# Attention scores from 32-row tiles, one exponential for two heads

## The edit

The keys stay in `kstack`, 32 rows a head and all 2,048 columns, and `kz` is dropped, with its memsets on GpSimd and its twelve copies by DMA. A score matmul reads the 32 rows of its head alone, of the keys and of the queries; the two heads of a pair stand in different rows and write different halves of a PSUM pair. The maxima keep `pair[0]` and `pair[1]` in turn. The exponentials have `pair[2]`: before, one head had one half of it and the next head the other; now both heads fill both halves, and one instruction takes the exponential of 128x1024. The probabilities are held in 6 buffers of 1,024 columns, not 12 of 512. The masks of both heads are added behind both score matmuls.

```diff
-PEXP = 12
+PEXP = 6
@@ exp_tiles
-            for h0 in range(0, R, hs) for kt in range(TB * qb + TB) for r in range(hs)]
+            for h0 in range(0, R, hs) for kt in range(TB * qb + TB) for r in range(0, hs, 2)]
@@ attention_plan
-            plan.append(("exp", s, 2 * i))
+            plan.append(("exp", s, i))
...
-            plan.append(("exp", s, 2 * i + 1))
@@ sync_stage1
-                if it == ("kT", 0, 0):
...
-                        sp.dma_start(kz[HP * r:HP * (r + 1), g0:G, r, B * b:B * (b + 1)],
-                                     kstack[HP * r:HP * (r + 1), g0:G, :]).then_inc(S["kz_loaded"], 16)
@@ gpsimd_stage1
-                nc.gpsimd.memset(kz[:, :, :, B * b:B * (b + 1)].bitcast(U32), 0).then_inc(S["zeroed"], 1)
@@ scalar_stage1
-                    nc.scalar.activation(pexp[n % PEXP][:, c0:B], pair[2][:, n % 2, c0:B], ACT.Exp,
+                    nc.scalar.activation(pexp[n % PEXP][:, :, c0:B], pair[2][:, :, c0:B], ACT.Exp,
@@ tensor_stage1, max
                     for j in range(2):
-                        m = mm(ps[:, j, 0:w], qt[s % 2][:, P * t:P * (t + 1)], kz[:, g, 2 * pr + j, B * c:B * c + w],
+                        rows = slice(HP * (2 * pr + j), HP * (2 * pr + j + 1))
+                        m = mm(ps[:, j, 0:w], qt[s % 2][rows, P * t:P * (t + 1)], kstack[rows, g, B * c:B * c + w],
                                start=True, stop=not diag)
-                        if diag:
-                            m = mm(ps[:, j, w - P:w], ident_b[:], mask_q[:], start=False, stop=True)
+                    for j in range(2 if diag else 0):
+                        m = mm(ps[:, j, w - P:w], ident_b[:], mask_q[:], start=False, stop=True)
@@ tensor_stage1, exp
-                    if n >= 2:
-                        pe.wait_ge(S["exp_done"], n - 1)
-                    ps = pair[2][:, n % 2, c0:B]
+                    if n:
+                        pe.wait_ge(S["exp_done"], n)
+                    ps = pair[2]
                     diag = kt >= TB * qb
-                    m = mm(ps, kz[:, g, r, P * kt:P * (kt + 1)], qmt[(s + half) % 2][:, c0:B],
-                           start=True, stop=not diag)
-                    if diag:
-                        m = mm(ps[:, 0:P], ident_b[:], mask_k[:], start=False, stop=True)
+                    for j in range(2):
+                        rows = slice(HP * (r + j), HP * (r + j + 1))
+                        m = mm(ps[:, j, c0:B], kstack[rows, g, P * kt:P * (kt + 1)], qmt[(s + half) % 2][rows, c0:B],
+                               start=True, stop=not diag)
+                    for j in range(2 if diag else 0):
+                        m = mm(ps[:, j, c0:c0 + P], ident_b[:], mask_k[:], start=False, stop=True)
@@ tensor_stage1, pv
-                    for k, (kt, r, c0) in enumerate(tiles):
-                        m = mm(o_ps[HP * r:HP * (r + 1), c0:B], v[:, kt, HP * g:HP * (g + 1)],
-                               pexp[(n + k) % PEXP][:, c0:B], start=(kt == 0), stop=(kt == TB * qb + TB - 1))
+                    for k, (kt, r0, c0) in enumerate(tiles):
+                        for r in (r0, r0 + 1):
+                            m = mm(o_ps[HP * r:HP * (r + 1), c0:B], v[:, kt, HP * g:HP * (g + 1)],
+                                   pexp[(n + k) % PEXP][:, r - r0, c0:B],
+                                   start=(kt == 0), stop=(kt == TB * qb + TB - 1))
```

More of the change, by code:

```diff
@@ L130, in attention_plan @@
         qb, g = divmod(s, G)
-        n = len(exp_tiles(s)) // 2
+        n = len(exp_tiles(s))
         side = {}
@@ L325, in sandwich_kernel @@
     pv_no = index_of(plan1, ("pv",))
-    pv_of = [pv_no[("pv", s, i // heads_at_once(s))] for s in range(NS) for i in range(len(exp_tiles(s)))]
+    pv_of = [pv_no[("pv", s, 2 * i // heads_at_once(s))] for s in range(NS) for i in range(len(exp_tiles(s)))]
     end_no = index_of(plan1, ("max_end",))
@@ L398, in sandwich_kernel @@
         ktok = sb(r2, "ktok", [P, TB, G * R * HP], BF16)
-        kstack = sb(r2, "kstack", [P, G, B], BF16)
+        kstack = sb(r2, "kstack", [P, G, T], BF16)
         qkv = sb(r2, "qkv", [P, TB, NQKV], BF16)
@@ L418, in sandwich_kernel @@
         wo = sb(r2, "wo", [P, KC, D], BF16)
-        kz = sb(r2, "kz", [P, G, R, T], BF16)
-        xn_tile = lambda b, t: (xn[:, t, :] if b == 0 else
-                                kz[:, b - 1, t // 2, B * (NB - 1) + D * (t % 2):B * (NB - 1) + D * (t % 2 + 1)])
+        xn_later = sb(r2, "xn_later", [P, NB - 1, TB, D], BF16)
+        xn_tile = lambda b, t: xn[:, t, :] if b == 0 else xn_later[:, b - 1, t, :]
         qtok = [sb(r2, f"qtok{i}", [P, TB, G * R * HP], BF16) for i in range(2)]
         v = sb(r2, "v", [P, NT, G * HP], BF16)
-        pexp = [sb(r2, f"pexp{i}", [P, B], BF16) for i in range(PEXP)]
+        pexp = [sb(r2, f"pexp{i}", [P, 2, B], BF16) for i in range(PEXP)]
         qt = [sb(r2, f"qt{i}", [P, B], BF16) for i in range(2)]
@@ L440, in sandwich_kernel @@
                 "ld_13_0 ld_13_1 ld_13_2 ld_13_3 ld_2 "
-                "padded zeroed "
+                "padded "
                 "ve_ready sd_ready rs_ready "
                 "xn_ready roped "
-                "kz_first kz_loaded "
                 "max_full max_read exp_full exp_done "
@@ L488, in sync_stage1 @@
             for it in plan1:
-                if it == ("kT", 0, 0):
[L491 to L502, removed]
-                        sp.dma_start(kz[HP * r:HP * (r + 1), g0:G, r, B * b:B * (b + 1)],
-                                     kstack[HP * r:HP * (r + 1), g0:G, :]).then_inc(S["kz_loaded"], 16)
-                elif it[0] == "prep13":
+                if it[0] == "prep13":
                     j = it[1]
@@ L565, in gpsimd_stage1 @@
         def gpsimd_stage1(pool, link):
[L566 to L569, removed]
-                nc.gpsimd.memset(kz[:, :, :, B * b:B * (b + 1)].bitcast(U32), 0).then_inc(S["zeroed"], 1)
-                pool.wait_ge(S["zeroed"], b + 1)
             link(nc.gpsimd.memset(half[:], 0.5))
@@ L598, in gpsimd_stage1 @@
                         pool.wait_ge(S["padded"], 1)
-                        zero_block(0)
                         link(nc.gpsimd.memset(minus_half[:], -0.5))
-                        zero_block(1)
+                        nc.gpsimd.memset(qtok[1][:].bitcast(U32), 0).then_inc(S["padded"], 1)
+                        pool.wait_ge(S["padded"], 2)
                 elif it[0] == "rope" and it[1] >= 2:
-                    if it[1:] == (NB - 1, 0):
-                        pool.wait_ge(S["misc_full"], misc_no[("xT", NB - 1)] + 1)
-                        zero_block(NB - 1)
                     rope(pool, link, *it[1:])
-                elif it == ("qT", 3):
-                    zero_block(2)
                 elif it[0] == "decay":
@@ L799, in scalar_stage1 @@
                     b, h = it[1:]
[L800 to L803, removed]
+                    cp(kstack[:, 2 * h:2 * h + 2, B * b:B * (b + 1)], misc_bf_of(it)).then_inc(S["misc_drained"], 1)
                 elif kind == "qT":
@@ L907, in tensor_stage1 @@
                         pe.wait_ge(S["misc_drained"], misc_no[("qT", s)] + 1)
[L908 to L911, removed]
+                        pe.wait_ge(S["misc_drained"], misc_no[("kT", qb, g // 2)] + 1)
                     n = max_no[it]
@@ L926, in tensor_stage1 @@
                     kt, r, c0 = exp_tiles(s)[i]
-                    n = exp_no[it]
                     half = r // heads_at_once(s)
@@ L930, in tensor_stage1 @@
                         pe.wait_ge(S["misc_drained"], misc_no[("qmT", s, half)] + 1)
-                    if n >= 2:
-                        pe.wait_ge(S["exp_done"], n - 1)
-                    ps = pair[2][:, n % 2, c0:B]
+                    n = exp_no[it]
+                    if n:
+                        pe.wait_ge(S["exp_done"], n)
+                    ps = pair[2]
                     diag = kt >= TB * qb
-                    m = mm(ps, kz[:, g, r, P * kt:P * (kt + 1)], qmt[(s + half) % 2][:, c0:B],
-                           start=True, stop=not diag)
-                    if diag:
-                        m = mm(ps[:, 0:P], ident_b[:], mask_k[:], start=False, stop=True)
+                    for j in range(2):
[4 more added lines that the diff above has]
+                        m = mm(ps[:, j, c0:c0 + P], ident_b[:], mask_k[:], start=False, stop=True)
                     m.then_inc(S["exp_full"], 1)
@@ L943, in tensor_stage1 @@
                     hs = heads_at_once(s)
-                    tiles = exp_tiles(s)[hs * j:hs * (j + 1)]
-                    n = exp_no[("exp", s, hs * j)]
-                    pe.wait_ge(S["exp_done"], n + hs)
+                    tiles = exp_tiles(s)[hs // 2 * j:hs // 2 * (j + 1)]
+                    n = exp_no[("exp", s, hs // 2 * j)]
+                    pe.wait_ge(S["exp_done"], n + hs // 2)
                     if j == 0 and s:
                         pe.wait_ge(S["o_evac"], s)
-                    for k, (kt, r, c0) in enumerate(tiles):
```

(4 more changed lines are left out.)

## The program it belongs to

```python
q = x @ Wq + bq ; k = x @ Wk + bk ; v = x @ Wv + bv      # then rotary embedding of q and k
attn = einsum('bikgd,bjkd->bkgij', qg, k) * scale         # g: 4 query heads to a key head
attn = where(causal, attn, finfo.min)
p = softmax(attn.astype(float32), axis=-1).astype(bf16)
out = einsum('bkgij,bjkd->bikgd', p, v)
return out @ Wo
```

## The kernel as it stood

| | |
|---|---|
| time, median of 3 (range) | 945.74 us (943.51 to 946.23) |
| span of the profiled execution | 941.2 us |
| PE, DVE, ACT, POOL busy | 823.2, 631.3, 557.7, 406.3 us |
| exponentials L821 | x640, 322.5 us busy, first 46.2 us, last 498.9 us |
| maxima L742 | x320, 327.4 us busy, first 36.3 us, last 466.8 us |
| chain that ended last | PE 54%, DVE 27%, ACT 8% |

### Profiler output for the unedited kernel

One profiled execution on the slowest core, in us unless ns is written; L12 is line 12 of the kernel. 1 busy time (PEld: TensorE's weight loads), 2 busy tenths in 40 slices (PEclk: granted clock), 3 DMA queues, 4 the chain that ended last, 5 costly groups with the idle time before them and its releaser, 6 DMA issues.

```text
span 941.2 us, 13347 instructions
## 1 busy us (share of the span) xinstructions
PE 823.2 (87%) x4689; PEld 515.4 (55%) x4740; DVE 631.3 (67%) x1150; ACT 557.7 (59%) x1047; POOL 406.3 (43%) x445
## 2 busy tenths in 40 slices
PE   1477799889888989999988998989989999999994
PEld 0244344434333333433325876768768778778883
DVE  7877888888888989999704566576774474462211
ACT  1156498769878779899895455545533443443322
POOL 6101759105930304000002566357656665756763
PEclk9689899999999999999999999999999999999998
DMA  3001000200001000000000000013111011011000
GB/s 96 23 1 24 13 34 1 68 1 1 3 22 46 1 1 1 25 22 1 1 1 1 23 23 24 21 59 108 60 46 45 23 46 46 23 46 45 23 0 22
DMA packets 20306, 25.18 MB, mean 27 GB/s; under 512 B 2800, under 2 KB 18672, under 8 KB 19216
## 3 DMA queue, kind: packets, MB, share of 16 engines
q1 hardware_dynamic: 20240, 24.34, 8.2%
HBM read 20.07 MB, written 2.16 MB: 24 GB/s over the span
## 4 chain that ended last, share of the span: by engine, by line
PE 54%; DVE 27%; ACT 8%; issue 6%; POOL 4%; DMA 1%; SPq 0%; ACTq 0%; POOLq 0%; DVEq 0%
DVE pmax L742 12%; PE pair L935 10%; PE pair L918 8%; PE pair L1426 4%; PE pair L1427 4%; PE pair L1428 4%; PE tail L950 3%; PE pair L1389 3%; ACT pexp L821 3%; PE pair L1390 3%; PE pair L1391 3%; PE pair L1420 2%; PE pair L1421 2%; DVE dtmp L692 1%; POOL act L1136 1%
## 5 line engine op out<-in xcount | busy, mean ns | idle before, releaser
L821 ACT ACTIVATE pexp<-pair 128x512 bf16<-128x512 f32 (+3 forms) x640 | 322.5, 534 | 80.8 <-PE pair L938 55.0
L742 DVE TENSOR_REDUCE pmax<-pair 128x2 f32<-128x1024 f32 (+3 forms) x320 | 327.4, 1060 | 57.1 <-PE pair L918 36.9
L935 PE MATMUL pair<-qmt,kz 128*128 128x512 bf16 (+3 forms) x611 | 212.0, 355 | 14.9 <-ACT pexp L821 8.3
L918 PE MATMUL pair<-kz,qt 128*128 128x512 bf16 (+3 forms) x618 | 177.2, 357 | 34.0 <-DVE pmax L742 25.5
L1263 DVE TENSOR_TENSOR act<-act,pair 128x512 f32<-128x512 f32 x96 | 65.8, 686 | 189.5 <-ACT act L1176 189.4
L1107 POOL TENSOR_TENSOR hid<-act,hid 128x512 fp32r<-128x512 f32 x96 | 125.5, 1308 | 136.3 <-ACT hid L1148 136.3
L1148 ACT ACTIVATE hid<-act 128x512 fp32r<-128x512 f32 x96 | 60.5, 630 | 142.9 <-POOL act L1136 120.6
L935 PEld LDWEIGHTS pair<-qmt,kz 128*128 128x128 bf16 x640 | 62.4, 98 | 128.6 <-ACT pexp L821 93.1
L640 POOL TENSOR_TENSOR sdb<-veb,half 128x4 bf16<-128x4 bf16 x12 | 12.4, 1032 | 225.1 <-DVE veb L684 225.1
L1136 POOL TENSOR_TENSOR act<-act,wb 128x512 f32<-128x512 f32 x64 | 88.4, 1381 | 46.7 <-DVE act L1263 46.7
L918 PEld LDWEIGHTS pair<-kz,qt 128*128 128x128 bf16 x640 | 58.6, 100 | 80.0 <-DVE pmax L742 45.1
(11 more groups left out here) (199 smaller groups left out, 1390.7 us busy)
## 6 DMA issues: line engine op xcount, KB each, us to landing
wb<-router_rows SPq DMA_DIRECT2D x8, 1024.0 KB, 4.6
stage<-in_wg SPq DMA_DIRECT2D x8, 256.0 KB, 2.7
stage<-in_wu SPq DMA_DIRECT2D x8, 256.0 KB, 3.0
stage<-in_wd SPq DMA_DIRECT2D x8, 256.0 KB, 5.1
out_x<-x SPq DMA_DIRECT2D x4, 512.0 KB, 2.9
kz<-kstack SPq DMA_DIRECT2D x12, 128.0 KB, 2.4
x<-in_x SPq DMA_DIRECT2D x4, 256.0 KB, 3.3
stage<-in_w1t SPq DMA_DIRECT2D x2, 512.0 KB, 4.0
```

The source lines that it names most:

```text
L742: nc.vector.tensor_reduce(pmax[s % 2][:, R * t + 2 * pr:R * t + 2 * pr + 2, c], pair[max_no[it] % 2][:, :, 0:w], AX.X, ALU.max).then_inc(S ...
L821: nc.scalar.activation(pexp[n % PEXP][:, c0:B], pair[2][:, n % 2, c0:B], ACT.Exp, scale=DH ** -0.5).then_inc(S["exp_done"], 1)
L918: m = mm(ps[:, j, 0:w], qt[s % 2][:, P * t:P * (t + 1)], kz[:, g, 2 * pr + j, B * c:B * c + w], start=True, stop=not diag)
L935: m = mm(ps, kz[:, g, r, P * kt:P * (kt + 1)], qmt[(s + half) % 2][:, c0:B], start=True, stop=not diag)
```

## A guess before measuring

ACT's exponentials and its waits for PE were to set the attention's pace: 288 us plus 160 of waits give 448, plus 13 and 8, less 3, 466 us against 453 before. Forecast 958 us, range 932 to 982.

## Timing with the edit

New time over old: 1.150, so slower.

The changed kernel takes 1,087.8 us (median of 4, 1,082.0 to 1,090.8) against 945.1 us before: a ratio of 1.150, 95% interval 1.147 to 1.154. That is 143 us slower, far outside the range.

What follows compares the result with a forecast made beforehand.

Steps and rivals of the forecast that it cites:

- the loss lies in the attention: Attention stage, about 36 to 500 us: loss in the last two quarters, the rest of the kernel unchanged; slower given chance 0.68.
- The exponential's own time: ACT in the attention: 1.03 us for 1,024 columns against 1.2, all 320 pairs about 288 us.
- two 32-row matmuls run at once: Score matmuls on PE: two 32-row ones were assumed to run together, as four 32-column ones do in 0.40 us.
- TensorE's time for scores therefore falls by about half: PE in the attention: about half of its time for scores removed if two 32-row matmuls run at once.
- For a matmul of 0.39 us: At each pair's exponential ACT waits for PE's release, a 0.39 us matmul, its second half and the way back.
- a wait of 0.5 us a pair: ACT's wait before each exponential with one buffer: about 0.5 us, 320 times, 160 us in all.
- ACT's other work would fall into the waits: Attention: most of ACT's 40 us of other work falls into the gaps between exponentials; 13 us added.
- 8 for TensorE being elsewhere: Attention: 8 us added for PE being in a transpose or a maximum when ACT frees the buffer.
- The sum: Span of the exponentials in the attention: 466 us forecast, against 453 before the change.
- the early blocks of queries stay about even: Early strips of the attention: about as long as before, with the loss in the last two quarters.
- A start earlier by 3 us: Start of the kernel: dropping the zeroed copy of the keys with its stores takes 3 us off.
- The rival: Attention: a 0.4 us gap hides all ACT's other work, span 416 to 425 us, kernel 915 to 925; faster 0.25.

## Afterwards

### Why the prediction was wrong

The main cause, outright: the change does two things that each cost more than it saves. One PSUM buffer for the exponentials of both heads makes ScalarE (ACT) and TensorE (PE) take turns, and score matmuls on 32 rows leave TensorE at the lower of its two clock levels. With the single buffer alone, matmuls of full height (128 rows) and mostly at the full clock, the kernel took 1,053.5 us, 107 more than before. With the 32 rows alone and the two buffers kept it took 1,107.4 us, 161 more, with TensorE 92 to 94% busy from 200 to 500 us and its 512-column score matmuls at about 600 ns and not 390. Both together take 1,087.8 us, 143 more. The costs do not add. A likely reason is that with both heads in one turn two 32-row matmuls run at once: TensorE's busy time for a 512-column score matmul of the exponentials was 0.30 us there, and 0.51 with the 32 rows alone.

Step by step:

- **That the loss lies in the attention, and that the kernel gets slower: right.** The last exponential starts at 640.5 us and not at 498.9. What follows it took 447.5 us, and 442.3 before.
- **The exponential's own time: right.** Forecast 1.03 us for 1,024 columns and 288 us in all; measured 1.023 and 286.4 us.
- **That two 32-row matmuls run at once: right.** A pair lasts 0.61 us, one 0.60.
- **That TensorE's time for scores therefore falls by about half: wrong.** Before, the score matmuls kept it busy for 212.0 and 177.2 us with 4% of their records missing; after, for 173.4 and 173.9 us. What the pairing saves, the lower clock level takes back.
- **"For a matmul of 0.39 us", and from it a wait of 0.5 us a pair: wrong, the first step that failed.** The duration was taken from full-height matmuls at the full clock. In the changed kernel it was about 0.60 us for 888 of the 896 full-width score matmuls, so the wait was 0.70 us in a full pair (two heads, 512 queries each) without masks and 1.03 with them. The waits before exponentials were forecast at 160 us, and measured at 226.6. Where the clock was up, in the run with the maxima back at full height, the wait was 0.48 us: the chain of the estimate held, its duration did not.
- **That ACT's other work would fall into the waits, with 13 us left over and 8 for TensorE being elsewhere: wrong, the second step that failed, and no smaller.** From the first exponential's start to the last one's end there are 601 us; 286.4 are exponentials and 226.6 waits before them, and 88 are left, where the forecast had 21. About 48 us of those are ACT's other work (its busy time less the exponentials) and about 40 are waits of its own, of which there were 11 before. Each of these copies needs a result of TensorE, most of them transposes, that stands in TensorE's ordered queue, and that queue stands still while it waits for ACT to free the buffer. In the run with the single buffer alone about 70 us were left, and in the run with the maxima back at full height 76. These sums come from the traces; no run took the term apart.
- **The sum: 466 us for the stretch of the exponentials, measured 601.** Some 67 of the 135 us between them are the waits before exponentials, and some 67 ACT's other work with its own waits. A right duration of the matmul alone would not have saved the forecast: with the clock mostly up, in the run with the maxima at full height, the kernel still took 1,026.3 us, above the range of 932 to 982.
- **That the early blocks of queries stay about even: right for the first, not for the second.** From one block's first exponential to the next one's, the four blocks of 512 queries took 66, 94, 137 and 156 us before and 73, 126, 178 and 224 after.
- **A start earlier by 3 us: too little.** The first exponential starts at 39.6 us and not at 46.2. The copies that fell away were 20, twelve of 128 KB and eight of 64.
- **"PE and DVE then have slack": right as a share, and no help.** DVE (VectorE) was busy 68 of 100 us between 300 and 400, and waited 126 us before full-width maxima, 46 before the change. The maxima's matmuls stand in the same queue behind those of the exponentials.
- **The rival, that a relieved TensorE makes it faster: not borne out, and not tested by itself.** In no run was TensorE's work on scores halved. With 32 rows for the maxima alone the kernel took 949.9 us in one execution, against 943.5 to 947.0, but one score matmul of the exponentials and two of the maxima took 0.65 us in both kernels: what ran at once was lost again at the changes of height. The rival's own sum was off by some 6 us too: 416 to 425 us in place of 453 give 909 to 918 us, not 915 to 925.

How the 143 us divide: putting the maxima's matmuls back at 128 rows returned 62 us (1,026.3 us), although two matmuls of a maximum then no longer run at once. Some 48 us of it came back in the waits before exponentials (178.5 us, not 226.6). So at least that much hangs on the height of the matmuls, and the clock is the difference that the trace shows: 452 ns for a 512-column score matmul of the exponentials, not 601. The 82 us that are left belong to the single buffer together with stretches at the low clock that remained; how they divide stays open. The 32 rows were not bad in themselves: with the single buffer and the maxima at full height, 32 rows for the exponentials' matmuls took 27 us off (1,053.5 to 1,026.3 us).

The Trainium skill, in "TensorE: Matmul & The Clock Gate", section "What's actually happening", says that the low clock is the default and that activity releases it. The first half fits the changed kernel, whose score matmuls took 0.60 us from the first strip (one key head, one block of queries) on. For the second the run with 32 rows alone shows TensorE at the low level while it was 94% busy, with every score matmul on 32 rows, and here the measurement decides.

The masks are full-height matmuls between 32-row ones. They start 0.54 us after the score pair, while 512 columns pass in 0.42 us when the next matmul has the same height: some 0.12 us more at such a change. At the upper level it was 0.32 us against 0.22. By the Trainium skill, "TensorEngine Tiling (Array Packing)", section "Key Properties", a change of the tiling mode drains the engine; the trace agrees.

### What to carry to other kernels

Where one engine fills a PSUM buffer and another empties it, a larger instruction that takes both halves saves its fixed cost (here 0.11 us a pair by the busy times) and gives up the overlap (here a wait of 0.5 to 0.7 us a pair, and 1.03 with masks); count the whole round trip at each turn before merging. Using a quarter of TensorE's rows is not free of side effects: check after the change what a matmul of unchanged form takes (here the values' matmuls went from 389 to 605 ns). Here the kernel was 62 us faster with half of its score matmuls back at full height. And do not let copies that need TensorE's results hide "in the gaps" of an estimate when those results sit in the ordered queue that makes the gaps. Last, matmuls that run at once can save nothing when matmuls of another height stand between them: with 32 rows for the maxima alone, the saving and the changes of height came out even.

### What the runs showed of the hardware that was not expected

- **With every score matmul on 32 rows TensorE stayed at 1.2 GHz through the attention**, some 600 us (512-column means of 591 to 612 ns in every stretch from 60 us to its end), at up to 94% busy. With half of the score matmuls at 128 rows the level was mostly 2.4 GHz: 405 ns a matmul with 32 rows in the maxima alone, and 426 to 452 ns with 32 rows in the exponentials alone and the single buffer. The added rows held zeros.
- **The granted clock in the profile can be wrong; the matmuls' durations are the better witness.** The changed kernel's window from 200 to 300 us reads 1.00, from 400 to 470 us 0.50, and the same matmuls took 603 ns from 200 to 300 and 603 ns from 385 to 560:

```profile
L901 PE MATMUL pair<-qmt,kstack 32*128 32x512 bf16 x76 | 23.1, 603 | 12.2 <-ACT pexp L787 11.4 <-ACT qmt L753 0.4
...
L901 PE MATMUL pair<-qmt,kstack 32*128 32x512 bf16 x158 | 48.0, 603 | 35.4 <-ACT pexp L787 34.3
```

  Four executions of the kernel with 32 rows alone read mean clocks of 0.883, 0.990, 0.702 and 0.881 and lasted 1,107.0 to 1,108.4 us. The Trainium skill warns of it in "TensorE: Matmul & The Clock Gate", section "Seeing it yourself": the records of clock changes have been seen to be unreliable. These runs agree.
- **Full height does not keep the clock by itself.** With the single buffer and every score matmul at full height, the last strip has no maxima. From 580 to 600 us TensorE was busy 14.8 of 20 us, the granted clock was 0.50, and its 512-column score matmuls took 622 ns, after 384 ns from 300 to 500 us. Before the change the last strip, with TensorE busy 27.2 of 30 us, kept a granted clock of 1.00. What makes the difference stays open: between 400 and 500 us TensorE was busy 74.8 of 100 us with the clock up.
